# Relational passes: gathered rows held as three exact bf16 terms and multiplied in three bf16 products

## The edit

A row of 128 fp32 values is kept as three bf16 terms: the value rounded (HIGH), what is left rounded (MID), and what is then left (LOWER). The two row tables in DRAM hold these 384 bf16 values (768 bytes a row, before 132 fp32 values, 528 bytes), the ring holds them with a column of ones behind, the one-hots are bf16, and each tile takes three bf16 products with the same one-hot, all into the bank of the step. The slice of the one-hot given to TensorE is 128 columns wide, 120 before. The prologue and the rows between the passes are split on VectorE by four operations each; the first pass puts a tile's own rows together again by two additions.

```diff
 W = D + H
+TERMS = 3 * D
+TW = TERMS + 4
+MID, LOWER, HIGH = 0, D, 2 * D
+UNIT = 4
 TOP = max((NT - 1) * W, (SLOTS - 1) * G * W, TILES, NT * P)
...
 QPACK = 1024
-PTOP = (QSLOTS - 1) * G * W * QPACK + GROUPS
+PTOP = (QSLOTS - 1) * G * TW // UNIT * QPACK + GROUPS
+OHW = G * KW + P - KW
 XROWS = N - (QT - 1) * TN
...
 
-    htab = [nc.dram_tensor(f"htab{k}", (QT * TN, W), F32, kind="Internal").ap() for k in range(2)]
+    htab = [nc.dram_tensor(f"htab{k}", (QT * TN, TERMS), BF16, kind="Internal").ap() for k in range(2)]
     partial = nc.dram_tensor("partial", (QSTEPS, KW * W1), F32, kind="Internal").ap()
...
         key_f = sbuf(relational, "key", [P, TILES + G])
-        dst_f = sbuf(relational, "dst_all", [P, TILES])
+        dst_f = sbuf(relational, "dst_all", [P, TILES], I16)
         qbase = sbuf(relational, "qbase", [P, QPLANE])
-        cont = sbuf(relational, "cont", [P, QPLANE])
+        cont = sbuf(relational, "cont", [P, QPLANE], BF16)
         tabs = sbuf(relational, "tabs", [P, QPLANE], I32)
...
 
-            rows = sbuf(stack, f"{name}_g", [P, QSLOTS * G * W])
+            rows = sbuf(stack, f"{name}_g", [P, QSLOTS * G * TW], BF16)
             return rows, [sem(f"{name}_gathered{k}") for k in range(QSLOTS)], sem(f"{name}_slots_free")
...
                 pool.indirect_dma_start(
-                    rows[:, (k * G + q) * W:(k * G + q + 1) * W], None, table,
+                    rows[:, (k * G + q) * TW:(k * G + q) * TW + TERMS], None, table,
                     bass.IndirectOffsetOnAxis(ap=src_i[:, g * G + q:g * G + q + 1], axis=0)).then_inc(landed[k], 16)
 
         ring_stack = outer.enter_context(ExitStack())
         ring1 = ring_of(ring_stack, "p1")
+
+        def ones_of(ring):
+
+            return ring[0][:, :].rearrange("p (t w) -> p t w", w=TW)[:, :, TERMS:TERMS + 1]
+
+        def part_of(tile, first, n):
+
+            return tile.rearrange("p (i w) -> p i w", i=n)[:, :, first:first + D]
 
...
                 xin = [sbuf(st, f"t1_x{k}", [TN, BT * D]) for k in range(NX)]
-                hb = [sbuf(st, f"t1_h{k}", [TN, BT * W]) for k in range(NH)]
+                hb = [A_all[0:TN, 2 * CE + k * (BT * TERMS // 2):2 * CE + (k + 1) * (BT * TERMS // 2)].bitcast(BF16) for k in range(NH)]
                 stat = [sbuf(st, f"t1_st{k}", [TN, BT, nc.vector.BN_STATS_DIM]) for k in range(2)]
...
                         for b in range(NB):
-                            sp.wait_ge(s_hn, b + 1)
+                            sp.wait_ge(s_split, b + 1)
                             sp.dma_start(htab[0][b * BT * TN:(b + 1) * BT * TN, :].rearrange("(i p) w -> p i w", p=TN),
-                                         hb[b % NH][:, :].rearrange("p (i w) -> p i w", w=W)).then_inc(s_out[b % NH], 16)
+                                         hb[b % NH][:, :].rearrange("p (i w) -> p i w", w=TERMS)).then_inc(s_out[b % NH], 16)
                             if b == 3:
...
                         nc.gpsimd.memset(src_i[:, TILES:], 0).then_inc(s_iota, 1)
-                        for k in range(NH):
-                            nc.gpsimd.memset(hb[k][:, :], 1.0).then_inc(s_iota, 1)
+                        nc.gpsimd.memset(ones_of(ring1), 1.0).then_inc(s_iota, 1)
                         for k in range(NH):
...
                                                    ALU.mult, ALU.mult).then_inc(s_rs, 1)
+
+                        def split(b):
+
+                            k = b % NH
+                            rows = xin[b % NX][:, :].rearrange("p (i d) -> p i d", i=BT)
+                            high, mid, low = (part_of(hb[k][:, :], at, BT) for at in (HIGH, MID, LOWER))
+                            dve.wait_ge(s_hn, b + 1)
+                            if b >= NH:
+                                dve.wait_ge(s_out[k], 16 * (b // NH))
+                            link(v.tensor_copy(high, rows))
+                            link(v.tensor_tensor(rows, rows, high, ALU.subtract))
+                            link(v.tensor_copy(mid, rows))
+                            v.tensor_tensor(low, rows, mid, ALU.subtract).then_inc(s_split, 1)
 
...
                             inverse(b)
+                            if b >= 1:
+                                split(b - 1)
                             more(b)
+                        split(NB - 1)
                         counted(COUNTS * (NB - COUNT_AT), len(counts))
...
                         def rows(b):
-                            k, to = b % 2, hb[b % NH]
+                            k, to = b % 2, xin[b % NX]
                             act.wait_ge(s_rs, b + 1)
-                            if b >= NH:
-                                act.wait_ge(s_out[b % NH], 16 * (b // NH))
                             for q in range(BT):
-                                last = a.activation(to[:, q * W:q * W + D], xin[b % NX][:, q * D:(q + 1) * D], ACT.Relu,
+                                last = a.activation(to[:, q * D:(q + 1) * D], to[:, q * D:(q + 1) * D], ACT.Relu,
                                                     scale=rs[k][:, 1, q:q + 1], bias=rs[k][:, 2, q:q + 1])
...
                 gath, s_g, s_free = ring
-                onehot = [sbuf(st, f"{name}_oh{k}", [P, G * KW]) for k in range(QLOOK)]
+                onehot = [sbuf(st, f"{name}_oh{k}", [P, OHW], BF16) for k in range(QLOOK)]
                 acc = [sbuf(st, f"{name}_acc{k}", [KW, W1]) for k in range(ALOOK)]
                 S = [sbuf(st, f"{name}_s{k}", [TN, NREL * W1]) for k in range(2)]
                 parts = NREL + (1 if first else 0)
                 St = sbuf(st, f"{name}_st", [P, parts * TN])
                 wrel = sbuf(st, f"{name}_w", [P, parts * D])
                 own_at = EB * ATTR + EB * NREL // 2 + P + EB
-                own = [local[0:TN, own_at + k * D:own_at + (k + 1) * D] for k in range(2)]
+                own = local[0:TN, own_at:own_at + D]
+                rest = local[0:TN, own_at + D:own_at + 2 * D]
+                terms = [sbuf(st, f"{name}_own{k}", [TN, TERMS], BF16) for k in range(2 if first else 0)]
                 brow = local[0:1, own_at + 2 * D:own_at + 3 * D]
                 inv = sbuf(st, f"{name}_inv", [TN, NREL])
                 fixed = psum(st, f"{name}_cols", [P, 512])
                 colsp, ratio, biasp = fixed[:, 0:KW], fixed[0:TN, P:P + NREL], fixed[0:TN, 2 * P:2 * P + D]
-                pg = [psum(st, f"{name}_pg{k}", [P, 512])[0:KW, 0:W1] for k in range(BANKS)]
+                pgw = [psum(st, f"{name}_pg{k}", [P, 512]) for k in range(BANKS)]
+                pg = [one[0:KW, 0:W1] for one in pgw]
                 pr = psum(st, f"{name}_pr", [P, 512])
...
                             if k == 0 and first:
-                                sp.dma_start(own[odd], table[ds(n * TN, TN), 0:D]).then_inc(s_sr[odd], 16)
+                                sp.dma_start(terms[odd][:, :], table[ds(n * TN, TN), :]).then_inc(s_sr[odd], 16)
                             sp.dma_start(S[odd][k * WN:(k + 1) * WN, :],
...
                         def match(s, k, gp1):
-                            v.scalar_tensor_tensor(onehot[k][:, :].rearrange("p (t n) -> p t n", t=G),
+                            v.scalar_tensor_tensor(onehot[k][:, 0:G * KW].rearrange("p (t n) -> p t n", t=G),
                                                    key_f[:, ds(within(gp1 * G - G, TILES - G), G)].rearrange("p (t a) -> p t a", a=1).to_broadcast([P, G, KW]),
                                                    qbase[:, ds(s, 1)],
                                                    colsp.rearrange("p (a n) -> p a n", a=1).to_broadcast([P, G, KW]),
                                                    ALU.subtract, ALU.is_equal).then_inc(s_oh, 1)
+
+                        links = 4 if first else 2
 
...
                                 v.tensor_scalar(inv[:, :], S3[:, :, D], 1.0, None, ALU.max).then_inc(s_c, 1)
+                                if first:
+                                    v.tensor_tensor(rest, terms[odd][:, MID:MID + D], terms[odd][:, LOWER:LOWER + D], ALU.add).then_inc(s_c, 1)
                             if here and k == 3:
-                                dve.wait_ge(s_c, 2 * n + 1)
+                                dve.wait_ge(s_c, links * n + links // 2)
                                 v.reciprocal(ratio, inv[:, :]).then_inc(s_c, 1)
+                                if first:
+                                    v.tensor_tensor(own, rest, terms[odd][:, HIGH:HIGH + D], ALU.add).then_inc(s_c, 1)
                             if here and k == 4:
-                                dve.wait_ge(s_c, 2 * n + 2)
+                                dve.wait_ge(s_c, links * n + links)
                                 v.tensor_tensor(S3[:, :, 0:D], S3[:, :, 0:D],
...
                         v.memset(acc[ALOOK - 1][:, :], 0.0).then_inc(s_set, 1)
+                        for k in range(QLOOK):
+                            v.memset(onehot[k][:, G * KW:], 0.0).then_inc(s_set, 1)
+                        if not first:
```

(69 more changed lines are left out.)

## What the kernel has to compute

```python
h = jnp.maximum(_layernorm(x, axis=-1), 0.0)                # x: (12500, 128) float32
# relational layers, 10 relations, 400000 edges sorted by dst
def _rgcn_layer(x, src, dst, edge_type, w_rel, root, bias):
    N = x.shape[0]
    seg = dst * NUM_REL + edge_type                          # edge_type: argmax over 10 columns
    xs = x[src]
    sums = jax.ops.segment_sum(xs, seg, num_segments=N * NUM_REL)
    cnt = jax.ops.segment_sum(jnp.ones(seg.shape, x.dtype), seg, num_segments=N * NUM_REL)
    mean = (sums / jnp.maximum(cnt, 1.0)[:, None]).reshape(N, NUM_REL, -1)
    return jnp.einsum('nrd,rdo->no', mean, w_rel) + x @ root + bias
h = jax.nn.relu(_rgcn_layer(h, ..., w_rel1, root1, b1))
x = x + _rgcn_layer(h, ..., w_rel2, root2, b2)
# then an attention layer (4 heads of 32) over the same edges
h = jnp.maximum(_layernorm(x, axis=-1), 0.0)
x = x + _L1_gnn_ref(h, edge_index, W_l, W_r, att, bias)
```

## Where the time went without the edit

| | value |
|---|---|
| time, median of 3 runs | 12210.18 us |
| range of the runs | 12204.61 to 12216.56 us |
| span of the profiled execution | 15584.2 us |
| PE busy | 9888.0 us (63%), 59600 instructions |
| PEld busy | 8866.2 us (57%), 59600 instructions |
| DVE busy | 7693.5 us (49%) |
| ACT busy | 1836.2 us (12%) |
| POOL busy | 8975.1 us (58%), 9487 instructions |
| products of both relational passes, first and last start | 207.6 and 10400.3 us |
| mean granted TensorE clock | 0.788 of full speed |

### One profiled run, no edit

The page is one execution under the profiler, slowest core; times in us unless marked ns, Lnnn a source line. Parts: engine busy times, 40 slices in busy tenths (PEclk is TensorE's granted clock), DMA queues, the critical chain, the costliest instruction groups (busy, mean ns, idle before and its releaser), DMA issues. The chain is left out here.

```text
span 15584.2 us, 234541 instructions
## 1 busy us (share of the span) xinstructions
PE 9888.0 (63%) x59600; PEld 8866.2 (57%) x59600; DVE 7693.5 (49%) x17406; ACT 1836.2 (12%) x4779; POOL 8975.1 (58%) x9487
## 2 busy tenths in 40 slices
PE   3666666666666666666666666655666666666666
PEld 3555566666666555555555555554555555555555
DVE  4444344444444444434555555553555555555556
ACT  1000000000000000000000000003333333333333
POOL 4666655555555466665555555536655565565565
PEclk7777777888787777777888878777878888888888
DMA  5554344444444333333444444435666666666666
GB/s 128 117 116 103 68 85 87 87 87 88 85 88 86 69 67 68 67 69 80 86 86 86 86 85 85 84 87 160 188 178 185 184 190 186 180 192 186 180 186 190
DMA packets 1349027, 1836.55 MB, mean 118 GB/s; under 512 B 281751, under 2 KB 913264, under 8 KB 1341525
## 3 DMA queue, kind: packets, MB, share of 16 engines
q1 hardware_dynamic: 814865, 881.15, 22.6%
q0 software_dynamic: 300000, 634.20, 20.4%
q10 hardware_dynamic: 232911, 306.19, 5.9%
HBM read 1361.75 MB, written 458.67 MB: 117 GB/s over the span
## 5 line engine op out<-in xcount | busy, mean ns | idle before, releaser
L280 POOL DMA_INDIRECT p_g<-htab,src_i x6250 | 5905.3, 945 | 4397.4 <-ACTq L689 2456.7
L902 PE MATMUL p_pg<-p_g,p_oh 128*120 x33600 | 5478.1, 325 | 2080.0 <-issue 1731.4
L902 PEld LDWEIGHTS p_pg<-p_g,p_oh 128*120 128x120 f32 x33600 | 5061.6, 228 | 2465.9 <-issue 2426.0
L1275 POOL DMA_INDIRECT a_g<-xlw,src_i x3125 | 2981.6, 954 | 2125.5 <-SPq L1314 1119.6
L833 DVE SCALAR_TENSOR_TENSOR p_acc<-p_acc,cont,p_pg 120x129 f32<-120x129 f32 x3360 | 1163.6, 346 | 4820.2 <-PE p_pg L902 1842.3
L774 DVE SCALAR_TENSOR_TENSOR p_oh<-key,qbase,p_cols 128x600 f32<-128x600 f32 x3370 | 2808.0, 833 | 109.7 <-issue 55.4
L1779 PE MATMUL a_pg<-a_v,a_into 128*128 128x132 f32 x7000 | 1170.1, 326 | 1256.9 <-DVE A L1699 886.1
L1374 ACT ACTIVATE a_away<-a_dst,a_minus 128x640 f32 x727 | 602.8, 829 | 11321.5 <-issue 11109.0
L1779 PEld LDWEIGHTS a_pg<-a_v,a_into 128*128 128x128 f32 x7000 | 1060.9, 232 | 1318.9 <-issue 1233.8
L863 PE MATMUL p_pt<-ident,p_s 120*128 120x120 f32 x2100 | 383.1, 325 | 1414.5 <-DVE p_st L812 571.2
L1699 DVE TENSOR_TENSOR A<-a_pg,A 128x132 f32 x700 | 203.2, 290 | 1931.0 <-DMA x_dram<-A 1627.1
(11 more groups left out here) (233 smaller groups left out, 6660.6 us busy)
## 6 DMA issues: line engine op xcount, KB each, us to landing
a_xj<-xjw ACTq DMA_DIRECT2D x725, 330.0 KB
xjw<-a_g SPq DMA_DIRECT2D x625, 330.0 KB
partial<-p_acc SPq DMA_DIRECT2D x3360, 60.5 KB
a_dst<-in_dst_dram SPq DMA_DIRECT2D x625, 320.0 KB
p_s<-partial SPq DMA_DIRECT2D x2100, 60.5 KB
p_g<-htab,src_i POOLq DMA_INDIRECT x6250
a_g<-xlw,src_i POOLq DMA_INDIRECT x3125
a_xr<-xrw ACTq DMA_DIRECT2D x728, 66.0 KB
```

The costliest lines, as they stand in the source:

```text
L280: pool.indirect_dma_start(rows[:, (k * G + q) * W:(k * G + q + 1) * W], None, table, bass.IndirectOffsetOnAxis(ap=src_i[:, g * G + q:g * G ...
L902: last = t.matmul(pg[bank(c, k)], onehot[b][:, q * KW:(q + 1) * KW], gath[:, ds(to + q * W, W1)], start=(q == 0), stop=(q == G - 1))
L1275: pool.indirect_dma_start(gbuf[k][:, q * W:(q + 1) * W], None, xlw, bass.IndirectOffsetOnAxis(ap=src_i[:, (SLOTS * i + k) * G + q:(SLOTS * ...
```

## Expected

The prediction took TensorE's products to bound the relational passes. Saving 941 us a pass, 1882 us in all, and giving back 50 us, it summed 12210 - 1882 + 50 = 10378 us and predicted 10350 us, range 9850 to 11050.

## Timing with the edit

Slower: a run takes 6.7% more time than it did.

The changed kernel takes 13030.54 us (median of 4 runs, 13023.1 to 13038.04) where the kernel before takes 12210.61 us (4 runs, 12204.61 to 12216.56): the ratio is 1.0672, 95% interval 1.0659 to 1.0685. It is slower by 820 us.

What follows compares the result with a forecast made beforehand.

Steps and rivals of the forecast that it cites:

- TensorE's fp32 products pace the relational passes: Relational passes before the change: products, transposes and weight products on TensorE set the pace, 4553 us a pass.
- GpSimd's gathers need only 2953 us: Gathers in a relational pass: 3125 of 945 ns each, 2953 us, below TensorE's time.
- their gaps: Gaps between GpSimd's gathers, added without a number to the 2953 us a pass if bf16 products come faster.
- 0.227 us for each of the two records of an fp32 product: TensorE in the relational passes: 18 back-to-back matmul records take 4.09 us, so 0.227 us each.
- The sum that seemed to fit: Whole kernel before: two passes, 9106 us, plus attention gathers, 2982 us, make 12088 us, close to the measured 12210.18.
- The estimate of 0.114 us: Each bf16 product on TensorE takes half an fp32 record, 0.114 us, so 2873 us of products a pass.
- three row addresses a tile where there was one: Tile products: more row addresses, counted with prologue splitting and wider gathered rows as some 50 us in all.
- Its milder rival: TensorE products: weight loading and instruction stream don't shrink; 0.15 us each, 4500 us a pass, nearly all gain lost; no own chance.
- Its rival for a slower kernel: Each bf16 product with own load and address costs 0.227 us, 5720 us a pass, near 16000 us; chance of slower 0.05.
- Splitting and wider rows: VectorE's prologue splitting and wider rows in the gathers: with the row addresses, some 50 us given back.
- The bound that it gave: Relational passes with faster bf16 products: gathers become the bound, so the time can't fall much under 9800 us.

## Looking back

### Why the prediction was wrong

The prediction forecast 10350 us, that is a saving of some 1860 us; measured were 13030.54 us, 820 us more than before.

**What sets the pace before.** The prediction said that TensorE's fp32 products pace the relational passes, 4553 us each, and that GpSimd's gathers need only 2953 us. This step failed, and with it the whole saving. With four of five products left out, the kernel before took 12215.17 us, the same as with all of them. The gathers set the pace: each is busy for 0.945 us, but the next starts 1.25 us after it started, so that 3125 of them make 3906 us a pass; with the products cut, the gathers of the two passes took 3937 and 3902 us. The prediction took the mean length of a gather, as the page has it, for the interval, and named "their gaps" without a number, though the timeline of the kernel before shows gathers 1.25 us apart where they are back to back (starts at 7005.04, 7006.29 and 7007.54 us). The Trainium skill, page "Perfetto Trace Analysis", section "What "DMA-bound" means", counts a kernel as DMA-bound too when the track of the issuing engine's sequencer is solid with DMA slices, which is the making of descriptors and not the movement of data. The trace agrees but for the gaps: with the products cut, GpSimd had gather after gather in the relational passes, with 0.30 us between them, and the DMA engines' busy share was 0.54 to 0.56.

**How fast the fp32 products are.** The prediction took 0.227 us for each of the two records of an fp32 product, from one stretch of the timeline. The granted clock in that stretch was 0.52. Over the whole trace the records start 110 ns apart at the full 2.4 GHz and 214 ns apart at 1.2 GHz. With one gather in five left out the gathers of a pass took 3356 and 3428 us, so products and all that goes with them need no more than about 3400 us, and not 4553.

**The sum that seemed to fit.** Two passes of 9106 us of TensorE and 2982 us of attention gathers made 12088 us, close to the measured time, and the prediction took this as support. The sum that the runs bear out is of gathers: 9375 x 1.25 = 11719 us, and with a start of 131 us, pauses of 62 and 96 us and 150 us behind the last gather (all four from the kernel with one product in five) it is 12158 us. That the first sum fitted was luck: two errors in opposite directions (products too slow, gathers too fast) gave a sum as good as the right one.

**What a bf16 product costs.** The estimate of 0.114 us, half an fp32 record, was near the measured 0.124 us by luck, for another mechanism sets it. TensorE itself does such a product in 0.056 us at 2.4 GHz and 0.107 us at 1.2 GHz, as the changed kernel shows when its products read their rows from a fixed address; that is indeed half of an fp32 record at the same clock (110 and 214 ns). The Trainium skill, page "TensorE: Matmul & The Clock Gate", section "Wait — 56ns, not 53.3ns?", has 55.6 and 106.7 ns for back-to-back matmuls of 128 columns; the trace of the kernel with fixed addresses agrees, with 56 and 107 ns.

**Why the kernel is slower: the main cause.** The three products of a tile each carry a register operation for the address of their rows, and with it TensorE's instruction stream hands over a product mostly only every 0.124 us (66% of all starts), at full granted clock as at half. Three make 0.37 us a tile, where one fp32 product took 0.22 us at full clock (0.43 us at half). With all three products reading from a fixed address, their number and width kept and only the rows' values left out, the changed kernel fell from 13030.54 to 12266.05 us, back to the gathers' pace. This takes away the register operation and the product's address from a register together; which of the two costs the time isn't shown. With two of the three products one column wide in place of 128, the kernel took 13092.11 us: nothing gained, so it isn't TensorE's work on the columns.

A step of 15 products takes 15 x 0.124 = 1.86 us of the stream, and between the last product of a step and the first of the next the starts are often 0.378 us apart, 0.25 us more: 2.11 us, by this estimate 3545 us for the 1680 steps of a pass. That alone is less than the gathers' 3906 us, and where TensorE has nothing but these products the changed kernel's gathers keep their pace or nearly so: 800 in the 1000 us from 5000 us on, in the second pass, one every 1.25 us, and 774 in the 1000 us from 500 us on, in the first, one every 1.29 us. The time is lost where the transposes, the weight products and the work of the next stage go through the same stream: 723 gathers in the 1000 us from 7000 us on, one every 1.38 us, and 800 there with fixed addresses. The gathers of the passes took 4356 and 4146 us in place of the 3945 and 3906 us with fixed addresses. TensorE had some 500 us of room a pass or more before the change, which used it up and 240 to 410 us beyond it.

The prediction counted the "three row addresses a tile where there was one" among costs of 50 us together; this is the second step that failed, and the one that made the kernel slower: the products with their addresses cost 764 us over the same products without them. Its milder rival, weight loading and instruction stream that don't shrink with the type, at 0.15 us a product and 4500 us a pass, came nearest to the measured 0.124 us and to 4356 and 4146 us. It priced this as nearly no gain and not as a loss, since it took a pass before for 4553 us and not 3906. Its rival for a slower kernel, "its own load and address" at 0.227 us a product and near 16000 us, had the address right and the size wrong; the load isn't the cause, for as many loads are left with fixed addresses.

**The rest.** Splitting and wider rows cost about what the prediction gave for them and the addresses together, 50 us: the kernel with fixed addresses is 53 us above the kernel before, and its first gather starts at 164 us, where it was 131 us with the kernel before cut to one product in five. The bound that it gave, no lower than about 9800 us since the gathers then pace, was the right kind of limit with the wrong price; nor does it come out of its own terms, for 12210 less twice the difference of 4553 and 2953 us is 9010 us, and the gaps that make up the rest had no number. At 1.25 us a gather the passes can't go under the 3906 us that the gathers took before, so faster products could not have shortened them; with four of five products left out nothing was gained.

### What to carry to other kernels

Read an engine's pace from the starts of back-to-back work, together with the granted clock of that stretch; the mean length of an instruction leaves out what lies between two of them, and one stretch may be at half clock. Ask too what else goes through the engine in the same stretch: here the products alone fitted under the gathers, and the products with the transposes didn't. Where the profiled span is far from the timed one (here 15584.2 and 12210.18 us), a floor that adds up to the measured time is no proof: check each engine against the count of its own work times its interval. Before splitting one product into several narrow ones, count what the sequencer does for each (addresses, waits), for once a product is short, that and not the type or the width can be its price, as it was here.

### What the runs showed of the hardware that was not expected

- A bf16 product of 128 or 129 columns with an address from a register comes every 0.124 us (median), at the full clock as at half, and a product of one column as well; with a fixed address it comes every 0.056 us (2.4 GHz) or 0.107 us (1.2 GHz). Right behind longer work they come 0.056 us apart with an address from a register too (13% of the starts are less than 70 ns apart). The register operation itself is shown as 46 ns; what makes up the rest of the 0.124 us is open.
- Indirect gathers of 128 rows, back to back, start 1.25 us apart on GpSimd whether a row has 528 or 768 bytes; 0.30 us of it is a gap that the profile gives to nothing.
- The same kernel took 15584.2 us in its profiled execution and 12210.18 us in the timed ones. The four kernels run here and the changed one had spans within 0.2% of their timed medians. The slower profile was slower throughout: its gathers took 5010 and 5063 us in the relational passes and 4974 us in the attention pass, which took 3941 to 3948 us in the other five traces. Why is open.
- With two of three products cut to one column the granted clock fell (0.71 to 0.55 in the stretch from 5000 to 8000 us) and the kernel's time hardly moved (13030.54 to 13092.11 us).
